# Ranks kept in two PSUM banks, side work of TensorE two quads at a time, and degrees spread by transfers

## The diff under test

Ranks alternate between two PSUM banks (0 and 7) by quad. In place of `rebase` there is `settle`, which brings the other bank up to date from the hot tiles of the last two quads, and which waits for the positions of the quad before. TensorE takes the ranks of two quads and then the side work of both. `hot_w` is made two quads ahead, in a ring of six. The degrees for the look-ups are turned once, written to a DRAM table, and read back to all partitions by one broadcast transfer per window, where a matmul into PSUM did it before. The looked-up rows are added two quads after their look-up, and the planner places at most one look-up per PSUM bank in two quads. The sigmoids go to SBUF, since their bank is taken by the ranks.

```diff
 GATHERS = 15
-TABLE_LEAD = 4
+TABLE_LEAD = 8
+LOOK_LAG = 2
+DEGREE_ROWS = 4
 INDEX_RING = 8
-HOT_RING = 5
+HOT_RING = 6
+HOT_AHEAD = 2
 COUNT_RING = 4
...
 
+    degree_list = nc.dram_tensor("degree_list", (NW, NODE_P), F32).ap()
+
     def tiles(q):
...
                      + [(0, ("node", j, (j > j0) + 2 * (j < j1))) for j in range(j0, j1 + 1)]],
-            "look": [(0, ("look", k, late)) for k in range(NW) for late in range(2)],
+            "look": [(0, ("look", k, 0)) for k in range(NW)],
             "stats": [(0, ("stats", j, 0)) for j in range(NW)]}
...
     nodes, look_quad, look_end, look_bank = 0, NQ, quad0[2] + PIECE_LAG, {}
+    look_at = {}
     for q in range(2, NQ):
...
                 kind, b, part = todo[line][0][1]
-                if kind == "look" and (todo["hist"] or q < look_quad or b >= nodes):
-                    break
+                if kind == "look":
+                    spare = q + LOOK_LAG < look_end and b % 2
+                    if todo["hist"] or q < look_quad or b >= nodes or q < look_at.get(5 if spare else 6, 0) + LOOK_LAG:
+                        break
                 if kind == "degrees" and NW - len(todo["stats"]) < BATCHES[b + 1]:
...
                     look_quad = q + TABLE_LEAD
+                    put(q + 1, ("turn", 0, 0))
                 if kind == "look":
-                    look_bank.setdefault(b, 5 if q < look_end and b % 2 else 6)
+                    look_bank[b] = 5 if spare else 6
+                    look_at[look_bank[b]] = q
                 done = b + 1
-                if kind == "look" and part and done % X_WINDOWS == 0 and done <= GUESTS:
+                if kind == "look" and done % X_WINDOWS == 0 and done <= GUESTS:
 
                     out_quad[done // X_WINDOWS - 1] = q + REST_STORE
                     x_quad[X_ORDER.index(done // X_WINDOWS - 1)] = q + REST_LOAD
-                if kind in ("node", "degrees") or kind == "look" and not (part and q < look_end - 2):
+                if kind in ("node", "degrees", "look"):
                     break
     assert not todo["totals"] and not todo["stats"] and not todo["look"]
     after = [x[1] for kind in ("piece", "hist", "node") for x in todo[kind]]
+
+    def looks(q):
+        return [x[1] for x in side[q] if x[0] == "look"] if 0 <= q < NQ else []
 
...
         z_table = dst_parts[:, :, :].rearrange("p k t -> p (k t)").bitcast(F32)[:, 0:KZ * D].rearrange("p (c d) -> p c d", c=KZ)
+        degree_space = hot_dl[:, :, :, :, :].rearrange("p b g n t -> p (b g n t)").bitcast(F32)
         hot_z = hot_dh[:, :, :, :, :].rearrange("p b g n t -> p (b g n t)").bitcast(F32)[:, 0:2 * KZ * LOC].rearrange(
             "p (b c n) -> p b c n", b=2, c=KZ)
+        degree_t = degree_space[0:NW, 0:LOC]
+        degree_rows = degree_space[:, LOC:(1 + DEGREE_ROWS) * LOC].rearrange("p (b n) -> p b n", b=DEGREE_ROWS)
         ident = sb("ident", [P, P])
...
         bank = [ctx.enter_context(nc.psum_tensor(f"bank{i}", [P, 512], F32)) for i in range(8)]
-        ps_rank = bank[0][:, 0:SW * QUAD]
+        ps_rank = [bank[b][:, 0:SW * QUAD] for b in (0, 7)]
         ps_total = bank[1]
...
         ps_y = bank[6:8]
-        ps_degree = [bank[look_bank[k]][:, D:D + LOC] for k in range(NW)]
+        ps_degree = bank[6][0:NW, 0:LOC]
         ps_look = [bank[look_bank[k]][0:NODE_P, 0:D] for k in range(NW)]
-        ps_gate = bank[7][0:NODE_P, 0:2 * D]
 
...
 
+            def degree_row(k):
+
+                b = k % DEGREE_ROWS
+                if k >= DEGREE_ROWS:
+                    sp.wait_ge(s_hot_z, k - DEGREE_ROWS + 1)
+                sp.dma_start(degree_rows[:, b, :], degree_list[order[k], :].partition_broadcast(P)).then_inc(s_degree_row[b], 16)
+
             rows = [Rows(sp, mybir.EngineType.SP, s) for s in range(NS)]
...
                     sp.dma_start(z_table, z_in.rearrange("(c p) d -> p c d", p=P)).then_inc(s_table_in, 16)
+                if q == table_quad + 2:
+                    sp.wait_ge(s_turned_sb, 1)
+                    sp.dma_start(degree_list, degree_t).then_inc(s_degree_out, 16)
+                    sp.wait_ge(s_degree_out, 16)
                 for what, s, i in side_ahead[q]:
                     if what == "piece":
                         rows[s].load(i)
+                    elif what == "look":
+                        degree_row(s)
             for c in range(pieces[NS - 1]):
...
                 need(m)
-                m = mark(v.tensor_tensor(row, ps_gate[:, 0:D], row, ALU.add))
+                m = mark(v.tensor_tensor(row, gate[0:NODE_P, b, 0:D], row, ALU.add))
                 yield
                 need(m)
-                v.tensor_tensor(row, ps_gate[:, D:2 * D], row, ALU.add).then_inc(s_node, 1)
+                v.tensor_tensor(row, gate[0:NODE_P, b, D:2 * D], row, ALU.add).then_inc(s_node, 1)
                 yield
...
 
-            def look(k, late):
-                if late:
-                    row = base[0:NODE_P, order[k] % ROW_SLOTS, :]
-                    dve.wait_ge(s_look, k + 1)
-                    dve.wait_ge(s_node, k + 1)
-                    v.tensor_tensor(row, ps_look[k], row, ALU.add).then_inc(s_z_in, 1)
-                else:
-                    dve.wait_ge(s_spread, k + 1)
-                    v.tensor_tensor(hot_z[:, k % 2, :, :], ps_degree[k].unsqueeze(1).to_broadcast([P, KZ, LOC]),
-                                    row_z[:, :].unsqueeze(2).to_broadcast([P, KZ, LOC]), ALU.is_equal).then_inc(s_hot_z, 1)
+            def look_hot(k):
+                dve.wait_ge(s_degree_row[k % DEGREE_ROWS], 16 * (k // DEGREE_ROWS + 1))
+                if k >= 2:
+                    dve.wait_ge(s_look, k - 1)
+                v.tensor_tensor(hot_z[:, k % 2, :, :], degree_rows[:, k % DEGREE_ROWS, :].unsqueeze(1).to_broadcast([P, KZ, LOC]),
+                                row_z[:, :].unsqueeze(2).to_broadcast([P, KZ, LOC]), ALU.is_equal).then_inc(s_hot_z, 1)
+
+            def look_add(k):
+                row = base[0:NODE_P, order[k] % ROW_SLOTS, :]
+                dve.wait_ge(s_look, k + 1)
+                dve.wait_ge(s_node, k + 1)
+                v.tensor_tensor(row, ps_look[k], row, ALU.add).then_inc(s_z_in, 1)
 
...
                 if q >= HOT_RING:
-                    dve.wait_ge(s_rank, q - HOT_RING + 2)
+                    dve.wait_ge(s_rank, q - HOT_RING + 3)
                 hot_tiles(hot_w[:, q % HOT_RING, :, :, :], src_w, q, SW).then_inc(s_hot_w, 1)
 
             keys(0)
             for h in range(quad0[1]):
                 totals(h)
             starts(0)
-            hot_rows(0)
+            for q in range(HOT_AHEAD):
+                hot_rows(q)
             dve.wait_ge(s_made, 4)
             for q in range(NQ):
-                if q + 1 < NQ:
-                    hot_rows(q + 1)
+                if q + HOT_AHEAD < NQ:
+                    hot_rows(q + HOT_AHEAD)
+                for k in looks(q - LOOK_LAG):
+                    look_add(k)
                 for what, s, i in side[q] + (after if q == NQ - 1 else []):
...
                         piece(s, i)
-                for what, k, late in side[q]:
-                    if what == "look":
-                        look(k, late)
+                for k in looks(q + 1):
+                    look_hot(k)
+            for q in range(NQ - LOOK_LAG, NQ):
+                for k in looks(q):
+                    look_add(k)
             dve.wait_ge(s_z_in, NW)
...
                     act.wait_ge(s_index, q)
-                part = ps_rank.rearrange("p (g w t) -> p g w t", g=2, t=2)
+                part = ps_rank[q % 2].rearrange("p (g w t) -> p g w t", g=2, t=2)
                 for t in range(QUAD):
...
                         a.activation(rstd[0:NODE_P, 1, ws], rstd[0:NODE_P, 0, ws], ACT.Sqrt).then_inc(s_root, 1)
+                    elif what == "turn":
+                        act.wait_ge(s_turned, 1)
+                        a.activation(degree_t, ps_degree, ACT.Copy).then_inc(s_turned_sb, 1)
                     elif what == "clear":
...
                         act.wait_ge(s_pre, s + 1)
-                        if s >= 1:
-                            act.wait_ge(s_node, s)
-                        a.activation(ps_gate, gate[0:NODE_P, b, :], ACT.Sigmoid).then_inc(s_gate, 1)
+                        a.activation(gate[0:NODE_P, b, :], gate[0:NODE_P, b, :], ACT.Sigmoid).then_inc(s_gate, 1)
             def bias(w):
...
 
+            def hot_of(q):
+                return hot_w[:, q % HOT_RING, :, :, :].rearrange("p g w t -> p (g w t)")
+
+            def begin(s, to):
+                t_.matmul(to, ident[:, :], start_of[:, s % 2, :].rearrange("p (w g t) -> p g w t", g=2, t=2),
+                          start=True, stop=True)
+
             def rank(q):
                 s = segment_of(q)
                 if q == quad0[s]:
                     pe.wait_ge(s_starts, s + 1)
-                    t_.matmul(ps_rank, ident[:, :], start_of[:, s % 2, :].rearrange("p (w g t) -> p g w t", g=2, t=2),
```

(81 more changed lines are left out.)

## The program it belongs to

```python
h = jnp.maximum(_layernorm(x, axis=-1), 0.0)          # 12500 nodes x 256
in_deg  = jnp.minimum(segment_sum(ones, dst), 511)    # 212500 edges
out_deg = jnp.minimum(segment_sum(ones, src), 511)
edge_proj = edge_attr @ W_sum + b_sum                 # 212500 x 128 @ 128 x 256
sum3d = segment_sum(edge_proj, src)
cent_term = sigmoid(centralities @ W_cent + b_cent)
vor_term  = sigmoid(voronoi_values @ W_vor + b_vor)
x = x + h + z_in[in_deg] + z_out[out_deg] + cent_term + vor_term + sum3d
```

## Baseline

| what | value |
|---|---|
| time, median of three runs | 2380.5 us |
| time of the profiled execution | 2382.85 us |
| its span | 2381.1 us |
| TensorE (PE) matmul busy | 1728.7 us, 73% |
| VectorE (DVE) busy | 1776.1 us, 75% |
| ScalarE (ACT) busy | 903.7 us, 38% |
| GpSimd (POOL) busy | 1731.2 us, 73% |
| POOL, scatters from the line 542, x1660 | 1604.8 us busy, 967 ns each |
| PE, piece matmuls, line 1033, x5320 | 836.2 us busy, 305 ns each |
| DVE, one-hots of pieces, line 695, x1330 | 624.6 us busy, 470 ns each |
| DMA | 453.18 MB, mean 190 GB/s |
| chain that ended last | POOL 53%, issue 19%, DMA 14%, PE 7% |

### Profiler output for the unedited kernel

The page is one execution under the profiler, slowest core; times in us unless marked ns, Lnnn a source line. Parts: engine busy times, 40 slices in busy tenths (PEclk is TensorE's granted clock), DMA queues, the critical chain, the costliest instruction groups (busy, mean ns, idle before and its releaser), DMA issues.

```text
span 2381.1 us, 43804 instructions
## 1 busy us (share of the span) xinstructions
PE 1728.7 (73%) x10099; PEld 1345.9 (57%) x10099; DVE 1776.1 (75%) x5652; ACT 903.7 (38%) x4498; POOL 1731.2 (73%) x1769
## 2 busy tenths in 40 slices
PE   5756666666667567588777767679777778779887
PEld 2234445444455455376666556567666667668666
DVE  8946677887878664388887777869876678769777
ACT  3524333444444453244343444524333323310333
POOL 5777777777777777777777777777777777760766
PEclk7857776777756688699999988879999989989998
DMA  5356544444444445597777777579777688867997
GB/s 141 106 146 198 160 128 138 128 129 135 128 128 136 137 138 157 169 276 224 229 231 219 207 202 220 173 212 275 233 219 217 194 243 261 239 203 210 239 269 218
DMA packets 487360, 453.18 MB, mean 190 GB/s; under 512 B 64739, under 2 KB 449909, under 8 KB 487100
## 3 DMA queue, kind: packets, MB, share of 16 engines
q1 hardware_dynamic: 417854, 314.06, 48.4%
q0 software_dynamic: 65952, 123.52, 15.8%
q10 hardware_dynamic: 3294, 12.80, 1.6%
HBM read 320.32 MB, written 129.73 MB: 189 GB/s over the span
## 4 chain that ended last, share of the span: by engine, by line
POOL 53%; issue 19%; DMA 14%; PE 7%; ACT 3%; DVE 2%; SPq 1%; DVEq 0%; ACTq 0%; POOLq 0%
POOL sorted L542 52%; DMA edge_ring<-in_edge_attr_dram 6%; DMA sorted<-edge_ring,pos_i 4%; DMA edge_ring<-in_L_gnn_z_out_dram,out_i 3%; PE bank L1033 3%; ACT junk L885 2%; POOL edge_ring L553 1%; PE bank L979 1%; SPq L434 1%; DMA piece_ring<-sorted 1%; PE bank L1068 1%; PE bank L1049 0%; DVE hot_n L695 0%; DVE acc L722 0%; PE bank L1016 0%
## 5 line engine op out<-in xcount | busy, mean ns | idle before, releaser
L542 POOL DMA_INDIRECT sorted<-edge_ring,pos_i x1660 | 1604.8, 967 | 524.7 <-issue 492.8
L1033 PE MATMUL bank<-piece_ring,hot_n 128*125 128x129 f32 x5320 | 836.2, 305 | 148.6 <-DVE hot_n L695 129.9
L1033 PEld LDWEIGHTS bank<-piece_ring,hot_n 128*125 128x125 f32 x5320 | 752.6, 207 | 264.2 <-DVE hot_n L695 219.8
L695 DVE SCALAR_TENSOR_TENSOR hot_n<-bank,wkey,piece_ring 128x250 f32<-128x250 f32 x1330 | 624.6, 470 | 301.6 <-DMA piece_ring<-sorted 268.8
L885 ACT ACTIVATE junk<-bank,mark_col 128x100 bf16<-128x100 f32 x1664 | 543.6, 337 | 192.2 <-PE bank L1010 190.7
L900 ACT ACTIVATE edge_ring<-key_f 128x5 f32<-128x5 f32 x332 | 69.7, 210 | 1057.0 <-DMA edge_ring<-in_edge_attr_dram 1056.2
L1016 PE MATMUL bank<-hot_w,after_b 128*128 128x400 bf16 x416 | 166.8, 401 | 385.8 <-ACT junk L885 385.3
L722 DVE TENSOR_TENSOR acc<-bank,acc 125x129 f32 x1330 | 376.0, 283 | 49.4 <-issue 26.5
L885 ACT ACTIVATION_READ_ACCUMULATOR junk<-bank,mark_col 128x1 f32 x1664 | 333.4, 200 | 0.0
L1016 PEld LDWEIGHTS bank<-hot_w,after_b 128*128 128x128 bf16 x416 | 45.1, 108 | 426.4 <-ACT junk L885 425.9
L1068 PE MATMUL bank<-dst_parts,hot_dh 128*125 128x256 f32 x800 | 221.5, 426 | 12.5 <-DVE hot_dh L796 12.3
(11 more groups left out here) (109 smaller groups left out, 1306.3 us busy)
## 6 DMA issues: line engine op xcount, KB each, us to landing
piece_ring<-sorted SPq DMA_DIRECT2D x1330, 130.0 KB
edge_ring<-in_edge_attr_dram SPq DMA_DIRECT2D x332, 320.0 KB, 3.7
sorted<-edge_ring,pos_i POOLq DMA_INDIRECT x1660
base<-in_x_dram SPq DMA_DIRECT2D x20, 560.0 KB
out_dram<-base ACTq DMA_DIRECT2D x19, 560.0 KB
out_dram<-base SPq DMA_DIRECT2D x9, 560.0 KB
base<-out_dram SPq DMA_DIRECT2D x9, 560.0 KB
edge_ring<-in_L_gnn_z_out_dram,out_i POOLq DMA_INDIRECT x100, 7.1
```

The costliest lines, as they stand in the source:

```text
L542: g.indirect_dma_start(rows, bass.IndirectOffsetOnAxis(index, 0), edge_ring[:, slot, at, :], None).then_inc(s_scatter[slot], 16)
L695: v.scalar_tensor_tensor(out=hot_n[:, n % HOT_SLOTS, 0:G, :], in0=iota_ps.unsqueeze(1).to_broadcast([P, G, LOC]), scalar=wkey[:, s % 2, c: ...
L1033: last = t_.matmul(to, hot_n[:, n % HOT_SLOTS, k, :], piece_ring[:, n % PIECE_SLOTS, k, 0:SUM], start=(k == 0), stop=(k == ROW_GROUPS[s] - 1))
```

## Expected

GpSimd's one-by-one scatter issue was taken to bound the kernel: start 22 us, scatters 2111 us minus at most a few, 5 us to the first piece, tail 243 us, summing to 2381 us. Predicted 2379 us, range 2368 to 2392 us.

## Timing with the edit

Slower: a run takes 0.83% more time than it did.

| what | before | after |
|---|---|---|
| median time | 2383.29 us (10 runs) | 2403.12 us (9 runs) |
| ratio, 95% interval | | 1.0083, 1.0071 to 1.0094 |
| span of the profiled execution | 2381.1 us | 2397.8 us |
| first scatter issued | 21.95 us | 23.24 us |
| last scatter issued | 2133.01 us | 2152.96 us |

The kernel got slower by about 20 us. In the profiled executions the last scatter is issued 19.95 us later, and the part behind it is 3.3 us shorter. So the whole loss lies in the row of scatters that GpSimd issues one after another.

What follows compares the result with a forecast made beforehand.

Steps and rivals of the forecast that it cites:

- no change as the likeliest case: Whole kernel: time within 0.2% of before, chance 0.68; faster by over 0.2% had 0.17, slower 0.15.
- what sets the end: GpSimd: its 1,660 scatters, issued one by one from 21.95 to 2133.01 us, 1.27 us each, set the end.
- TensorE's wait for ScalarE before each rank correction: TensorE: 385.8 us of idle time that the change removes, lying beside GpSimd's issue.
- the tail behind the last scatter: After the last scatter: 5 us to the first piece, then 243 us of pieces, look-ups and products, not touched.
- scatters 2111 us minus at most a few us: GpSimd's row of scatters: 2111 us, with about 13 us that faster ranks could remove, nearly all of it unavoidable gaps.
- VectorE's added SBUF reads: Slower side, with transfers and limited looks: late pieces or issues 0.01 us longer, 17 us, 2397 us; slower had chance 0.15.
- already made several quads ahead: Positions for GpSimd's scatters: made several quads early, so the change's added work lies behind them, beside GpSimd's issue.
- load, 6.4 MB: Degree look-ups: 100 added broadcast transfers of 64 KB, expected beside GpSimd's issue, and named among the slower side's causes.
- pieces pushed past the last scatter: End of the scatters: part of the slower side, 2397 us, through limited looks, added SBUF reads and transfers.

## Looking back

### Why the prediction was wrong

The prediction was 2379 us, at most 2392 us, with no change as the likeliest case; 2403.12 us were measured, 0.83% more than the kernel before. About 3 us of the distance to 2379 us is the kernel before itself, which took 2383.29 us beside it and not 2380.5 us.

**Right: what sets the end.** It said that GpSimd's 1,660 scatters, one after another, set the end, and that TensorE's wait for ScalarE before each rank correction is off the path. In the trace TensorE's idle time there fell from 385.8 to 94.7 us, and the time did not fall at all: much of the idle time only moved, to the matmuls of the look-ups (12.5 us before, 237.0 us after). It also said that the tail behind the last scatter stays; it was 248.1 us before and 244.8 us after in the profiled executions.

**Wrong, and the main cause: the term "scatters 2111 us minus at most a few us".** The prediction had the row of scatters take 2111 us or a few less; it took 2129.7 us from the first issue to the last (23.24 to 2152.96 us). The sum took the length of one issue as fixed, and asked only whether something would make GpSimd wait. But the change makes three VectorE operations read both operands from SBUF where one came from PSUM: the two gate adds of each of 100 nodes, and the one-hot of each of 100 look-ups. A scatter issue that begins while such an instruction runs is held until it ends: the issue then ends 0.82 to 0.84 us after the instruction, and lasts up to 1.55 us in place of 0.96 us. After the change 121 issues lasted over 1 us, in place of 61, and 71 of them were held by one of the three; before, none was. The longer issues make 14.6 us of the 20. Giving back one PSUM operand to each of the three, with all else of the change kept, brought the issues' excess from 24.8 to 9.7 us (10.2 us before the change), and the ratio to the kernel before from 1.0083 to 1.0027. In that kernel 59 issues began while a look-up's one-hot ran, and none was stretched. And the sigmoids moved to SBUF in the kernel before, with nothing else of the change, cost 0.33% alone.

The prediction did name this as its way to the slower side, "VectorE's added SBUF reads" that stretch the issue by 0.01 us each, 17 us in all, 2397 us. The size came out (0.009 us each), but by luck: no row stood behind the 0.01 us, which was put down to several causes together, one of them the transfers, and the whole had a chance of 0.15. The trace of before already held the evidence: its few issues over 1 us all but vanish where no node is worked on (none between 200 and 400 us, one after 1800 us), and 57 of the 61 end 0.82 to 0.84 us after one of the 300 VectorE instructions of the nodes that have two SBUF operands there already. Looking at the spread of the issues' 967 ns, and not at the mean, would have shown it, and the change raises the 300 such instructions to 600.

The Trainium skill, "SBUF — State Buffer", section "SBUF: two separate sides", says that VectorE and GpSimd share one pair of SBUF ports under an exclusive lock, and that a VectorE operation with two SBUF inputs takes it against a GpSimd operation that reads SBUF. The traces agree: no long issue ended 0.82 to 0.84 us after a gate add or a look-up's one-hot that had an operand in PSUM, and 71 did after those with two SBUF operands. That the port is what is shared is the page's statement; the runs show only which operands cost. The section also says that whichever of the two starts first gets the pair for the whole instruction, and that "the other fully blocks". For VectorE's instruction the trace agrees: the 30 issues that began 0.05 to 0.51 us after the start of a one-hot all ended 0.83 us after its end. For GpSimd's issue it does not: one-hots that began 0.05 to 0.98 us after the start of an issue took no longer than 0.68 us, so the issue does not hold them off for its whole 0.96 us. This fits the small sum: the 300 added instructions take 41.7 + 43.6 + 68.1 = 153.4 us of VectorE's time and cost the issues about 15 us, since an issue pays only when its start falls into one of them.

**Wrong, and smaller: positions are "already made several quads ahead".** That lead was used up between 1990 and 2017 us, where GpSimd had three gaps of 2.00, 0.58 and 1.43 us. The new wait is VectorE's for the broadcast degree rows, 220.3 us in 69 waits. In the kernel with the three PSUM operands given back, this wait was 215.7 us; with the rows also requested two quads earlier it fell to 18.4 us, the gaps went, and the ratio to the kernel before went from 1.0027 to 1.0006. The prediction had counted these transfers as load, 6.4 MB, and not as latency in VectorE's program order.

**Not borne out: pieces pushed past the last scatter.** The prediction named this too as a way to a slower kernel. TensorE ended its part at 2146.3 us, 6.7 us ahead of the last scatter at 2152.96 us.

**Open.** About 2 us of the 20 lie in the usual spacing of the issues, 1.2638 us against 1.2626 us, and 1.3 us in a later first scatter; what sets either was not looked into.

### What to carry to other kernels

Where GpSimd's issue of indirect transfers sets the pace, look at the spread of one issue's duration and at what VectorE runs beside the long ones; leave one operand of VectorE's two-operand instructions in PSUM, even if it is a constant. Moving a buffer from PSUM to SBUF to free its bank has a price then, and the price stands on another engine's line. A ring of buffers helps only if its transfers are requested early enough to fill it, so their place in the queue's program order matters, and not only the number of slots.

### What the runs showed of the hardware that was not expected

A VectorE add of 125x256 f32 takes nearly the same with its first operand in SBUF as in PSUM (416 against 415 ns; the second add of a node 442 against 424 ns), while the scatter issues beside it last up to 0.6 us longer. So the cost can't be seen on VectorE's lines, only in the spread of GpSimd's durations and in the constant 0.83 us from the end of VectorE's instruction to the end of the issue that it held.

The usual spacing of the issues isn't the same in all traces either: 1.2626 us in the kernel before and 1.2644 us in the kernel with the three PSUM operands given back, 3 us over 1,660 issues. One execution of each kernel was traced, and no experiment was made on it.
